# A two-layer attention kernel: first projection in another order, second layer's weights loaded behind all sends, output pieces interleaved, and GpSimd adding the squares of three pieces

## The chip, the cores and the metric

The kernel runs on the eight NeuronCores of one Trainium2 chip. The metric is the time of one execution on the device in microseconds (us), which is that of the slowest core. Cores 0 to 3 are one die, 4 to 7 the other. The engines of a core are TensorE (PE in the rows; its weight loads PEld), VectorE (DVE), ScalarE (ACT), GpSimd (POOL) and SyncE (SP), which here issues all DMAs.

## The reference

The input x has four images of 256 channels and 64x64 = 4096 positions. Two layers follow one another, each added to its input.

```
# layer 0: non-local attention on the group-normalized input (32 groups)
s     = gn(x) * sigmoid(mean * cfc0 + std * cfc1)          # a gate per channel
theta, phi, g = 128x256 projections of s, with biases
attn  = softmax(theta^T phi, over 4096 keys);  nl = g attn^T
x1    = x + s + out_w nl + out_b
# layer 1: linear attention, 8 heads of 32, on gn(x1)
q = softmax(q, within a head) * scale;  k = softmax(k, over positions);  v = v / n
context = k v^T per head;  out = context^T q
y     = w_out out + b_out;  y = (y - mean_c) / sqrt(var_c + eps) * g      # over channels
result = x1 + y
```

## The kernel before

Two cores share an image. The host rotates the image's positions for the second one, so that each core computes queries and output of the first 2048 of "its" positions, while layer 0 is computed in full on both. Positions are worked in eight blocks of 512 (CK). Products of 32-bit numbers go as three passes over a high part and a low part: ScalarE makes the high part (a rounding copy), VectorE or GpSimd the low part (the difference), and TensorE multiplies high by high, high by low and low by high.

Every engine has its program written out by hand, with semaphores between them, and works it in order. There is no planner; the constants of the classes say in which step s of the main loop something stands.

**Start of layer 0.** SP loads the eight blocks of x, then the parameters and the four weights. VectorE takes statistics of each block as it lands (`chunk_stats`, L65) and then runs the gate chain (`gate`, L775 to L813) with short turns to TensorE (L573) and ScalarE (L713 to L722). `ab` holds the scale and shift per channel that come out. ScalarE then scales the projection weights into high parts (L726), VectorE makes their low parts (L822). Meanwhile TensorE issues products whose result nobody reads (`keep_clock`, L72): six calls when the last block has landed and 18 behind the group product. Then come the projections `BEFORE` = phi 0, theta 0, phi 1, phi 2, with the bias sums (L444) behind phi 0.

**Main loop of layer 0.** 128 cells of 128 queries by 1024 keys. Cell n: TensorE computes scores, VectorE takes them out of PSUM with their maximum (L861), ScalarE exponentiates (L617), VectorE turns 32x32 squares (L871), and SP sends the cell in four DMAs of 128 KB through SBUF to its place as probabilities (L312). ScalarE makes high parts from these (`prob_high`, L670), GpSimd low parts (L409; VectorE for the last twelve, L900), and TensorE weighs g with them (L513, L515, L524). `weigh` (L892) on VectorE multiplies a finished unit by the inverse of its sum; for the last unit `out_high_half` (L690), `out_low_half` (L905), the output product (L561 to L566), the residual (L915) and its statistics (L918) follow. SP's `sync` loop issues in the order of the cells; behind the send of cell 125 (`WEIGHTS_AT`) it loads layer two's weights (L1118: 768 KB, L1119: 256 KB), then sends cells 126 and 127, and behind them reads back six blocks of x1 (L353). ScalarE splits layer two's weights in steps 139 and 141 (`SPLIT_AT`, L1355 to L1357), GpSimd makes their low parts (L1151).

**Layer 1.** VectorE forms the normalization of x1 from the statistics (L1496 to L1513), while TensorE issues unread products again (14 calls behind the last output half, 6 behind the group product). A loop over eight blocks i follows, the second half of the image first (`NOQ` = 4, from there on with q). VectorE normalizes block i+1 (`t_norm`, L1522), ScalarE makes its high part (`t_high`, L1367), GpSimd its low part (`t_low`, L1157), TensorE the k product (L1203), the q and v products (L1213) and the context (L1261). ScalarE's queue in block i: exponentials of k (L1384, each with a correction factor L1386), `t_high(i+1)`, copy of v (L1400), q's high part (L1411), exponential of q (L1406). VectorE's: maxima of k (L1542, L1545), `q_low`, `t_norm(i+1)`, `q_shift` (L1578, L1580), sums of q, the turning of k (L1566), the context's sum.

**Output.** Five pieces of 256, 512, 512, 512 and 256 positions. For piece i: TensorE's product (`y_prod`, L1287, two halves of the channels), ScalarE's squares (L1420), VectorE's sum of the two (`squares`, L1603), TensorE's mean over channels (`var`, L1272), ScalarE's inverse deviation (L1429, L1432), VectorE's `z_and_y` (L1610, L1616), SP's store. `var(i-1)` stands between the two halves of `y_prod(i)`:

```
for o in range(KT):
    if i > 0 and o == 1:
        var(i - 1)
```

## Time and profile before

| | |
|---|---|
| median of 3 runs | 573.5 us (573.15 to 574.11) |
| the profiled execution, own time | 574.52 us |
| its span (core 5, the slowest of eight) | 572.8 us |
| spans of the cores 0 to 7 | 570.1, 567.6, 570.3, 567.5, 569.6, 572.8, 570.8, 569.6 us |
| busy on core 5 | PE 533.7 us (93%), DVE 467.2, ACT 392.8, POOL 342.9 |

The page of the profile cuts the span into 40 slices of 14.3 us and gives the busy share of each engine in tenths, and the clock that TensorE was granted:

```profile
PE   0799999999999999999999999999998899999883
DVE  4655889989799889879879988988978689788556
ACT  4434688878868877887877887787886445444453
POOL 6440018788978978978888897898850223333000
PEclk9999999999999999999999999999999799999998
```

A 9 stands for 90% or more. TensorE is filled from the third slice to the 30th; slices 31 and 32 (from 430 to 458 us) are the seam between the layers, and the last three the output.

### The profile page before, as it was taken

Reading aid. Unit: us, or ns where it says so; the run is one execution under the profiler, and the core shown is the slowest. Engines: PE = TensorE matmul, PEld = TensorE weight load, DVE = VectorE, ACT = ScalarE, POOL = GpSimd, SP = SyncE. Lnnn points to the kernel's source line nnn. Section 1 sums busy time; section 2 is a strip of 40 time slices with the busy share of each in tenths; the row PEclk is TensorE's granted clock in tenths of the full one; section 3 lists DMA queues with packets and bytes.
Section 4 is the critical chain, followed back from the end, with each engine's and each line's share of the span. In section 5 each row is a group of like instructions: output and inputs, shape, how many; then the busy total and the mean of one; then the engine's idle time right before and its main releaser. Section 6 shows DMA issues by size and latency. Waiting matters only on the chain. (4 is left out here: it accounts for less than half of the span.)

```text
span 572.8 us, 9344 instructions; the slowest of 8 cores (567.5 to 572.8 us)
## 1 busy us (share of the span) xinstructions
PE 533.7 (93%) x3288; PEld 476.3 (83%) x3288; DVE 467.2 (82%) x737; ACT 392.8 (69%) x602; POOL 342.9 (60%) x193
## 2 busy tenths in 40 slices
PE   0799999999999999999999999999998899999883
PEld 0677888999999999989999998999998889887762
DVE  4655889989799889879879988988978689788556
ACT  4434688878868877887877887787886445444453
POOL 6440018788978978978888897898850223333000
PEclk9999999999999999999999999999999799999998
DMA  8300688898888879878978878887778705322103
GB/s 228 102 2 0 205 259 190 209 230 197 201 201 228 226 172 251 227 164 238 233 176 233 223 194 206 216 232 175 227 213 200 242 3 82 64 38 48 27 19 128
DMA packets 114479, 96.06 MB, mean 168 GB/s; under 512 B 38272, under 2 KB 105472, under 8 KB 114432
## 3 DMA queue, kind: packets, MB, share of 16 engines
q1 hardware_dynamic: 114432, 95.46, 65.2%
q8 instruction: 26, 0.43, 0.3%
q14 instruction: 21, 0.17, 0.1%
HBM read 16.26 MB, written 8.39 MB: 43 GB/s over the span
## 5 line engine op out<-in xcount | busy, mean ns | idle before, releaser
L409 POOL TENSOR_TENSOR pT<-pT,ph 128x1024 fp32r<-128x1024 f32 x92 | 221.1, 2411 | 87.4 <-ACT ph L670 87.2
L861 DVE TENSOR_SCALAR_CACHE_REDUCE cells<-psA 128x1024 f32<-128x1024 f32 x128 | 154.3, 1206 | 35.2 <-PE psA L428 30.5
L871 DVE STREAM_TRANSPOSE cells<-cells 128x1024 f32<-128x1024 f32 x128 | 158.3, 1237 | 3.5 <-ACT cells L617 3.5
L670 ACT ACTIVATE ph<-pT 128x1024 fp32r<-128x1024 f32 x104 | 110.3, 1060 | 59.6 <-PE psO L515 43.6
L617 ACT ACTIVATE cells<-cells,nm 128x1024 f32<-128x1024 f32 x128 | 145.8, 1139 | 3.5 <-DVE nm L866 3.4
L513 PE MATMUL psO<-ph,gT_h 128*128 128x256 f32 x512 | 129.9, 286 | 3.2 <-ACT ph L670 3.2
L515 PE MATMUL psO<-ph,gT_l 128*128 128x256 f32 x512 | 129.2, 285 | 0.0
L513 PEld LDWEIGHTS psO<-ph,gT_h 128*128 128x128 f32 x512 | 98.6, 193 | 8.0 <-ACT ph L670 3.4
L424 PE MATMUL psA<-phi_h,th 128*128 128x512 f32 x256 | 103.2, 403 | 1.5 <-DVE phi_l L828 0.9
L515 PEld LDWEIGHTS psO<-ph,gT_l 128*128 128x128 f32 x512 | 98.6, 192 | 4.5
L428 PE MATMUL psA<-phi_l,th 128*128 128x512 f32 x256 | 100.5, 393 | 0.0
L425 PE MATMUL psA<-phi_h,th 128*128 128x512 f32 x256 | 100.0, 391 | 0.0
L524 PE MATMUL psO<-pT,gT_h 128*128 128x256 f32 x512 | 84.4, 287 | 0.0
L524 PEld LDWEIGHTS psO<-pT,gT_h 128*128 128x128 f32 x512 | 71.5, 192 | 0.0
L405 POOL TENSOR_TENSOR pT<-pT,ph 128x512 fp32r<-128x512 f32 x48 | 61.0, 1301 | 6.7 <-ACT ph L667 5.9
L428 PEld LDWEIGHTS psA<-phi_l,th 128*128 128x128 f32 x256 | 48.0, 188 | 11.4
L424 PEld LDWEIGHTS psA<-phi_h,th 128*128 128x128 f32 x256 | 48.1, 188 | 9.5 <-DVE phi_l L828 1.9
L425 PEld LDWEIGHTS psA<-phi_h,th 128*128 128x128 f32 x256 | 48.6, 190 | 6.1
L667 ACT ACTIVATE ph<-pT 128x512 fp32r<-128x512 f32 x48 | 27.7, 625 | 10.8 <-PE psO L515 9.0
L1157 POOL TENSOR_TENSOR l_t_l<-l_tf,l_t_h 128x1024 fp32r<-128x1024 f32 x7 | 16.7, 2389 | 26.7 <-ACT l_t_h L1367 26.7
L1163 POOL TENSOR_TENSOR l_qs<-l_qs,l_rq 128x512 f32<-128x512 f32 x8 | 8.4, 1049 | 30.5 <-DVE l_rq L1589 30.5
L384 POOL TENSOR_TENSOR x_l<-cells,x_h 128x1024 fp32r<-128x1024 f32 x8 | 18.7, 2363 | 12.6 <-DVE w_l L822 8.1
(200 smaller groups left out, 778.2 us busy)
## 6 DMA issues: line engine op xcount, KB each, us to landing
pT<-cells SPq DMA_DIRECT2D x512, 128.0 KB, 2.7
cells<-in_x SPq DMA_DIRECT2D x8, 512.0 KB, 10.1
xr<-in_x SPq DMA_DIRECT2D x7, 512.0 KB, 5.2
l_kT<-l_ke SPq DMA_DIRECT2D x28, 128.0 KB, 3.1
th_d<-th_out SPq DMA_DIRECT2D x6, 512.0 KB, 3.9
th<-th_d SPq DMA_DIRECT2D x6, 512.0 KB, 5.1
x_d<-xr SPq DMA_DIRECT2D x6, 512.0 KB, 4.0
l_xs<-x_d SPq DMA_DIRECT2D x6, 512.0 KB, 8.8
```

Of the source, the lines that this page charges most:

```text
L405: ins = pool.tensor_tensor(p, p.bitcast(F32), high.bitcast(F32), ALU.subtract)
L409: ins = pool.tensor_tensor(p, p.bitcast(F32), high.bitcast(F32), ALU.subtract)
L424: pe.matmul(out, lh, rh, start=start, stop=False)
L425: pe.matmul(out, ll, rh, start=False, stop=False)
L428: return pe.matmul(out, lh, rl, start=False, stop=stop)
L513: pe.matmul(psO[:, u % 2, 0:UNIT], self.gT_h[:, kt, :], self.ph[:, m % 2, i, :], start=(kt == 0), stop=False)
L515: ins = pe.matmul(psO[:, u % 2, 0:UNIT], self.gT_l[:, kt, :], self.ph[:, m % 2, i, :], start=False, stop=False)
L524: ins = pe.matmul(psO[:, u % 2, 0:UNIT], self.gT_h[:, kt, :], self.turned(u, kt), start=False, stop=(kt == L // P - 1))
L617: act.activation(self.cell(n), self.cell(n), ACT.Exp, bias=self.nm[:, r:r + 1], accum_out=self.den[:, u % 2, t, c:c + 1]).then_inc(self.ex ...
L670: ins = act.activation(self.ph[:, m % 2, :, :].rearrange("p k (a q) -> p a k q", q=QB), self.turned(u, at).bitcast(F32), ACT.Copy)
L861: ts_(self.cell(n), self.score_tile(n), 1.0, None, ALU.mult, ALU.max, accum_out=self.mx[:, r % 2, c:c + 1]).then_inc(self.evaced, 1)
L871: dve.transpose(self.cell(n), self.cell(n)).then_inc(self.flipped, 1)
```

## The change

The diff follows in full in all that the prediction speaks of; declarations are left out. It sets the bias sums ahead of the first projection and shortens `keep_clock` in four places, moves the wait for the first weights inside the gate chain, loads the last block of x in two halves, moves `load_weights` behind the send of cell 127, lets ScalarE normalize blocks 6 and 7 of layer 1 (`t_norm` in `act`), and in the output sets `var(i-1)` behind `y_prod(i)`, moves the last turn of q and gives GpSimd the sums of squares of pieces 1 to 3.

```diff
-    WEIGHTS_AT = CELLS - 3
-    SPLIT_AT = (139, 141)
+    SPLIT_AT = (140, 141)
...
+        for h in range(2):
+            at = slice(h * UNIT, (h + 1) * UNIT)
+            sp.dma_start(self.x_raw(NCK - 1)[:, :, at], x_v[:, :, tokens(NCK - 1)][:, :, at]).then_inc(self.x_halves[h], 16)
...
-            if n == self.WEIGHTS_AT:
-                for w in range(CELLS - self.RING, CELLS - self.RING + 2):
-                    sp.wait_ge(*self.sent(w))
-                load_weights()
...
+        for n in range(CELLS - self.RING, CELLS - self.RING + 2):
+            sp.wait_ge(*self.sent(n))
+        load_weights()
         sp.wait_ge(sh.scored, CELLS)
...
-        pe.wait_ge(self.x_piece[NCK - 1], 16)
+        pe.wait_ge(self.x_halves[0], 16)
         keep_clock(pe, psM[:, 0, 0:P], sh.grp[:], sh.ident[:], 6)
...
-        keep_clock(pe, psM[:, 0, 0:P], sh.grp[:], sh.ident[:], 18)
+        keep_clock(pe, psM[:, 0, 0:P], sh.grp[:], sh.ident[:], 11)
         pe.wait_ge(self.ab_ready, 1)
+        bias_sums()
         for what, c in self.BEFORE:
             projection(what, c)
-            if (what, c) == self.BEFORE[0]:
-                bias_sums()
...
-        keep_clock(pe, psO[:, 0, 0:P], sh.grp[:], sh.ident[:], 14)
+        keep_clock(pe, psO[:, 0, 0:P], sh.grp[:], sh.ident[:], 12)
...
-        act.wait_ge(self.ab_ready, 1)
+        act.wait_ge(self.step, self.STEPS)
+        act.wait_ge(self.w_loaded, 80)
...
             assert count[0] == self.R2
+            dve.wait_ge(self.w_loaded, 80)
             dve.wait_ge(self.root, 2)
...
+            ts_(self.ab[:, 2, :], self.ab[:, 0, :], 1.0, None, ALU.add)    # was ahead of the line for ab[:, 1, :]
...
-        for c in range(NCK):
+        for c in range(NCK - 1):
             dve.wait_ge(self.x_piece[c], 16)
             sh.chunk_stats(dve, c, self.x_raw(c)).then_inc(sh.stats, 1)
+        for h in range(2):
+            dve.wait_ge(self.x_halves[h], 16)
+            at = slice(h * UNIT, (h + 1) * UNIT)
+            ins = sh.chunk_stats(dve, NCK - 1 + h, self.x_raw(NCK - 1)[:, :, at])
+        ins.then_inc(sh.stats, 1)
         dve.wait_ge(sh.consts, N_CONSTS)
-        dve.wait_ge(self.w_loaded, 80)
...
+        for i in self.POOL_SQUARES:                                  # GpSimd, (1, 2, 3)
+            n = self.PIECES[i][1]
+            pool.wait_ge(self.sq_ready, i + 1)
+            pool.wait_ge(self.ss_ready, i)
+            if i >= 2:
+                pool.wait_ge(self.var_mm, i - 1)
+            pool.tensor_tensor(self.ssq[:, i % 2, 0:n], self.sqr[:, i % 2, 0, 0:n], self.sqr[:, i % 2, 1, 0:n],
+                               ALU.add).then_inc(self.ss_ready, 1)
...
             for o in range(KT):
-                if i > 0 and o == 1:
-                    var(i - 1)
+                if i == 1 and o == 1:
+                    var(0)
...
-        keep_clock(pe, ps[:, 0, 0:C], sh.grp[:], self.wf[:, 0, 0:C], 6)
+        keep_clock(pe, ps[:, 0, 0:C], sh.grp[:], self.wf[:, 0, 0:C], 4)
...
+            y_prod(i)
             if i == 1:
                 q_turn(self.LAST, 1)
-            y_prod(i)
+            if i > 1:
+                var(i - 1)
...
+        def t_norm(i):                                               # ScalarE
+            act.wait_ge(self.tl_ready, self.split(i - 1, 1))
+            for k in range(KT):
+                ins = act.activation(self.tf[:, k, :], self.xs[:, k, tokens(self.ORDER[i])], ACT.Identity,
+                                     scale=self.ab[:, 0, k:k + 1], bias=self.ab[:, 1, k:k + 1])
+            ins.then_inc(self.t_normed, 1)
...
             if self.NOQ < i < self.LAST:
+                t_norm(i + 1)
                 t_high(i + 1)
...
             if i == 1:
+                inverse_deviation(0)
+            square(i)
+            if i == 1:
                 q_high(self.LAST, 1)
-            if i > 0:
+            if i > 1:
                 inverse_deviation(i - 1)
-            square(i)
...
-            if self.NOQ < i < self.LAST:
-                t_norm(i + 1)
...
             if i == 1:
+                z_and_y(0)
+            if i not in self.POOL_SQUARES:
+                squares(i)
+            if i == 1:
                 q_low(self.LAST, 1)
-            squares(i)
-            if i > 0:
+            if i > 1:
                 z_and_y(i - 1)
```

## Rows read from the trace of the kernel before

**Rows 1.** Cores: span, mean granted clock of TensorE (all spans: table above).

```profile
core 5: 572.8 us, clock 0.989
```

**Rows 2.** Stretches of core 5: busy per engine (instructions), granted clock, DMA share, GB/s.

```profile
440.00:450.00 10.00, 6.81 (x40) 6.60 (x39) 8.42 (x13) 3.58 (x5) 0.00 (x0) 0.72 0.76 224
```

**Rows 3.** Groups by form: busy us, mean ns, idle before.

```profile
L918 DVE BATCH_NORM_STATS2 bst<-l_xs 128x6 f32<-128x256 f32 x4 | 1.5, 414 | 0.0
```

**Rows 4.** Time line of core 5, front: start us, us, engine, line, operation [idle before].

```profile
20.02 0.60 DVE L775 BATCH_NORM_AGGREGATE mv<-bst 128x2 f32<-128x48 f32 x2 [0.33 <-DMA wout_raw<-in_wout]
21.58 5.63 PE L72 MATMUL psM<-ident,grp 128*128 128x128 f32 x36
25.00 1.13 ACT L726 ACTIVATE w_h<-w_raw,ab 128x384 fp32r<-128x384 f32 x2 [0.77 <-DVE ab L813]
29.67 0.49 PE L434 MATMUL psM<-x_h,w_h 128*128 128x512 f32 x1
```

**Rows 5.** Time line of core 5, warming at the seam.

```profile
457.76 3.29 PE L72 MATMUL psO<-ident,grp 128*128 128x128 f32 x28
```

**Rows 6.** Time lines of core 5 at the seam (SP, ScalarE, TensorE, VectorE).

```profile
436.56 7.78 SPq L312 DMA_DIRECT2D pT<-cells  x8
...
444.02 1.06 ACT L670 ACTIVATE ph<-pT 128x1024 fp32r<-128x1024 f32 x1 [4.32 <-DMA pT<-cells]
...
445.13 0.58 PE L513 MATMUL psO<-ph,gT_h 128*128 128x256 f32 x1 [3.19 <-ACT ph L670]
...
456.04 0.41 DVE L892 TENSOR_TENSOR rb<-psO,rb 128x256 f32<-128x256 f32 x1
```

**Rows 7.** The same of core 1 (SP, VectorE).

```profile
434.67 7.03 SPq L312 DMA_DIRECT2D pT<-cells  x8
...
450.15 0.41 DVE L892 TENSOR_TENSOR rb<-psO,rb 128x256 f32<-128x256 f32 x1
```

**Rows 8.** DMA to landing: L1119 on cores 1 and 5, L353 on core 5.

```profile
DMA to landing us min/median/max: 4.9/4.9/4.9
...
DMA to landing us min/median/max: 7.0/7.0/7.0
...
DMA to landing us min/median/max: 6.4/8.8/10.1
```

**Rows 9.** GpSimd and VectorE of core 5 at 424 us, VectorE of core 1 at 451.

```profile
423.78 2.40 POOL L409 TENSOR_TENSOR pT<-pT,ph 128x1024 fp32r<-128x1024 f32 x1
...
424.57 2.69 DVE L900 TENSOR_TENSOR pT<-pT,ph 128x1024 fp32r<-128x1024 f32 x1 [2.31 <-ACT ph L670]
...
451.04 0.99 DVE L905 TENSOR_TENSOR nl_l<-rb,nl_h 128x256 fp32r<-128x256 f32 x1 [0.48 <-ACT nl_h L690]
```

**Rows 10.** Layer two on core 5: ScalarE's two-column-constant form, then block 5.

```profile
462.62 1.53 ACT L1373 ACTIVATE l_t_h<-l_xs,l_ab 128x512 fp32r<-128x512 f32 x2 [0.23 <-DVE l_ab L1513]
...
507.14 0.99 DVE L1522 TENSOR_SCALAR l_tf<-l_xs,l_ab 128x512 f32<-128x512 f32 x2
508.16 1.06 ACT L1367 ACTIVATE l_t_h<-l_tf 128x1024 fp32r<-128x1024 f32 x1 [0.64 <-DVE l_tf L1522]
509.80 0.69 DVE L1578 TENSOR_REDUCE l_rq<-l_ps 128x16 f32<-128x512 f32 x1 [1.67 <-issue]
519.14 0.99 DVE L1522 TENSOR_SCALAR l_tf<-l_xs,l_ab 128x512 f32<-128x512 f32 x2
```

**Rows 11.** Output on core 5: chain of waits (start us, us, what), then time line.

```profile
550.83 1.28 ACT l_sqr L1420 x2
552.13 0.70 DVE l_ssq L1603
552.88 1.13 PE l_ps L1272 x2
554.00 1.38 PE l_ps L1287 x6
...
569.34 0.88 DVE L1616 SCALAR_TENSOR_TENSOR l_xs<-l_z,pr,l_xs 128x256 f32<-128x256 f32 x2
```

More of the change, by code:

```diff
@@ L176, in __init__ @@
         self.psM = ctx.enter_context(nc.psum_tensor("psM", [P, 2, CK], F32))
-        self.x_piece = [sem(f"x_piece{c}") for c in range(NCK)]
+        self.x_piece = [sem(f"x_piece{c}") for c in range(NCK - 1)]
+        self.x_halves = [sem(f"x_halves{h}") for h in range(2)]
         self.w_loaded = sem("w_loaded")
@@ L288, in sync @@
         for c in range(NCK):
-            sp.dma_start(self.x_raw(c), x_v[:, :, tokens(c)]).then_inc(self.x_piece[c], 16)
+            if c < NCK - 1:
+                sp.dma_start(self.x_raw(c), x_v[:, :, tokens(c)]).then_inc(self.x_piece[c], 16)
+        for h in range(2):
+            at = slice(h * UNIT, (h + 1) * UNIT)
+            sp.dma_start(self.x_raw(NCK - 1)[:, :, at], x_v[:, :, tokens(NCK - 1)][:, :, at]).then_inc(self.x_halves[h], 16)
         sp.dma_start(sh.pr[:], par[:, :]).then_inc(self.w_loaded, 16)
@@ L709, in act @@
         for c in range(NCK):
-            act.wait_ge(self.x_piece[c], 16)
+            if c < NCK - 1:
+                act.wait_ge(self.x_piece[c], 16)
+            else:
+                for half in self.x_halves:
+                    act.wait_ge(half, 16)
             act.activation(self.x_h[c], self.x_raw(c), ACT.Copy).then_inc(self.xh_ready, 1)
@@ L774, in gate @@
             for k in range(KT):
-                ins = dve.bn_aggr(sh.mv[:, k, :], sh.bst[:, k, 0:NCK, :])
+                ins = dve.bn_aggr(sh.mv[:, k, :], sh.bst[:, k, :, :])
             link(ins)
@@ L811, in gate @@
             assert count[0] == self.STEPS
-            ts_(self.ab[:, 2, :], self.ab[:, 0, :], 1.0, None, ALU.add)
             stt(out=self.ab[:, 1, :], in0=gs[:, 0, :], scalar=-1.0, in1=self.ab[:, 0, :],
                 op0=ALU.mult, op1=ALU.mult).then_inc(self.ab_ready, 1)
+            ts_(self.ab[:, 2, :], self.ab[:, 0, :], 1.0, None, ALU.add)
         def fold_weights():
@@ L992 @@
     PIECES = [(0, CK // 2), (CK // 2, CK), (3 * CK // 2, CK), (5 * CK // 2, CK), (HALF - CK // 2, CK // 2)]
+    POOL_SQUARES = (1, 2, 3)
     ROOT = 4
@@ L1600, in squares @@
             dve.wait_ge(self.sq_ready, i + 1)
+            dve.wait_ge(self.ss_ready, i)
             if i >= 2:
```

## The prediction

> **What bounds the kernel now.** I read the cores first, then the busy time by stretches, then the time line of each stretch in which TensorE is not full, with the chain of waits as a check on the last one. The cores end between 567.5 and 572.8 us, and core 5, the profiled one, ends last [rows 1]. TensorE's row of the page shows 9 tenths or more in all slices from 43 to 440 us, so nothing there can be won by waits; only the two ends, the seam between the layers, and the second half of layer two have slack. At the seam core 5 shows 6.81 us of TensorE work in 10 us and a granted clock of 0.72 [rows 2]. The run of this profile took 574.52 us, 1.7 us around its span of 572.8, and stands 1.0 us above the median of 573.5 us.
>
> **Part 1, the front.** The gate chain waits 0.33 us for the last weight load before it aggregates; that wait moves behind the part that doesn't need it, where the load has long landed: -0.33 us. The last piece of x in two halves makes four statistics of 256 columns (414 ns each, less where one overlaps the next: 0.74 for two [rows 3]) out of two of 512 that ended at 19.69 and took 1.29: +0.2 us, at most 0.4. VectorE came from the piece before only 0.1 us ahead of the last, so the earlier landing of the first half gives nothing back. SP issues one more DMA, under a backlog of loads. The gate therefore gains about 0.1 us; bounds -0.3 to +0.3, the upper end if the halves load slower. What pays is the order on TensorE. Now 36 warming instructions end at 26.97 us, then come phi(0), the bias sums (1.45 us) and theta(0) at 29.67 [rows 3, 4]. ScalarE had the gate at 25.00 us, so TensorE and not the gate was late. With 11 calls in place of 18, 22 instructions are left. The 36 took 5.4 us, at pitches of 0.112 us (full clock: 28 in 3.1 us, [rows 5]) and twice that (lower clock), which is 12 slow and 24 fast; the 22 are then 12 slow and 10 fast, 3.8 us, and end at 25.3. Bias sums 1.45 and phi(0) 1.37 bring theta(0) to 28.1: **-1.5 us**. On cores where the clock rose earlier the gate becomes the limit at 24.8 us, and they gain about 1.0. Bounds: 0.6 (clock rises later) to 2.0 us (gate is the limit here). All behind it is a chain through a full TensorE, so the shift goes through to the seam. ScalarE's scaling of the weights starts 0.25 us sooner, and is not what phi waits for.
>
> **Part 2, the weights of layer two.** SP issues both loads between the sends of cells 125 and 126. The send of 126 starts at 436.56 us; ScalarE waits 4.32 us for it, until 444.02; TensorE idles 3.19 us, falls to its lower clock (1.2 of 2.4 GHz: 0.21 us a matmul of 256 columns, not 0.12), and the last weighing comes at 456.04, 19.5 us behind the issue [rows 6]. On core 1 it comes 15.5 us behind [rows 7], and there VectorE is the limit: from the flip of cell 127 to the last low part it runs without a gap. With the loads gone from ahead, every core should need 15.5: **-4.0 us** on core 5, 0 on core 1, and between them on the rest. What is late next: the flips of 126 and 127 are as before, and cell 127 lands about 9.2 us behind the first issue of 126, so no core gains below 15.5 by more than 0.3. The price is the loads' own lateness. They are issued 7.1 and 7.65 us behind the send of 126 (where core 1's eight issues end), and the second needs 4.9 us on core 1 and 7.0 on core 5 [rows 8], so the weights are there at 12.6 to 14.7. Two splits of about 1 us each follow on ScalarE, and queued behind them is the high half of the last weighed unit, due at 15.9: **+0.6 us** (0 to 1.5 by these latencies; the six loads of x1 issued right behind took up to 10.1, which would make +3.7). TensorE waits for that half, VectorE for TensorE. The output's low half on VectorE now meets GpSimd's six low parts of the weights, as it did on core 1 alone: 0.99 us there against 0.43 undisturbed [rows 9], **+0.5 us** (0 to 0.7, the length of one of them). Layer two's first matmul needs those low parts only some 9 us behind the last weighing, so their shift by about 4 us is hidden by the normalization; if the loads were 3 us later still, it would not be.
>
> **Part 3, warming at the seam.** 28 instructions take 3.29 us and hold the group product back until 460.89, with its input ready at 460.41; 24 give back 0.45 us. The six calls that follow become four, ahead of the first product, which then waits for the low part from VectorE and gains 0.15 beyond the shift: **-0.6 us** (-0.8 to 0) [rows 5].
>
> **Part 4, layer two's normalization on ScalarE.** The summary doesn't name it. Two blocks of x (two instructions each) go from VectorE (0.99 us together) to ScalarE. The question is where VectorE's time is short. It normalizes at 507.14, ScalarE makes the high part at 508.16 and the copy of v behind it, and VectorE, idle for 1.67 us, goes on with q's maximum at 509.80; the same rows stand 12.0 us later [rows 10]. So the freed microsecond falls in a stretch in which VectorE waits for that copy. On ScalarE the two instructions take 1.53 us (same shape, scale and bias from columns) and start when it has finished its exponentials, at 507.45, so the high part starts at 509.0, not 508.16. Behind it in ScalarE's queue stand the copy of v and q's high half; for them wait VectorE's q chain and GpSimd's low part, and for that TensorE, which starts the next k product 0.2 us behind GpSimd even now. +0.83 us, and twice, as VectorE runs from q's maximum to the next block's k maximum without a gap: **+1.65 us**. Bounds: -2.0 (VectorE's two microseconds count in full) to +2.5 (TensorE slips too).
>
> **Part 5, the output.** Now each piece of 512 runs a loop of 4.6 us: square 1.28, sum of squares 0.69, mean over channels 1.12, half a product 1.38 [rows 11], since the next piece's second half stands behind the mean of this one. After the change the product of piece 1 starts with the end of that of piece 0 (545.82) instead of behind the last turn of q (547.35), and each mean stands behind the whole next product. Walking it with the durations of the trace and 1.05 us for an addition on GpSimd (its 512-column product of two operands): products of pieces 1 to 4 end at 549.4, 552.6, 556.3 and 558.6; ScalarE squares piece 3 until 557.6 and has its inverse deviation of piece 1 at 555.3, of piece 2 at 559.0; VectorE then runs 2.82 us for each of pieces 1 and 2, 0.43 for the squares of piece 4, 2.77 and 1.75 for pieces 3 and 4, and ends at 566.8 where it ended at 570.22: **-3.4 us**. The sum on GpSimd is off this path: at 1.3 us (its dearest of this width) nothing moves, at 2.4 us 0.7. Bounds -4.0 to -1.3 (all three additions stall VectorE for 1.05 at most, less the slack).
>
> **Sum for core 5**: -1.5 -4.0 +0.6 +0.5 -0.6 +1.65 -3.4 = -6.75, so 566.05. Core 1, which has nothing to win at the seam: -1.0 +0.4 +0.5 -0.6 +1.65 -3.4 = -2.45 from 567.6, so 565.15. The cores come together, and one of the rest may be slowest by 0.3: 566.4, which is 6.4 us off the span. Taken from the median: 573.5 - 6.4 = **567.1 us**.
>
> **A rule against the change.** With GpSimd in its own instruction from 423.78 to 426.18, VectorE's subtraction of two SBUF tensors at 424.57 took 2.69 us instead of 1.22, ending 1.1 us behind GpSimd's end [rows 9]. The Trainium skill, SBUF — State Buffer, "Who interferes with whom", says that a VectorE instruction with two SBUF inputs and a GpSimd one that reads SBUF exclude each other for a whole instruction; by that rule, and the trace agrees, an addition moved to GpSimd isn't free where VectorE's last step (both inputs in SBUF) runs. By the rule the addition of piece 3 starts 0.4 us later and the sum stays; if all three collide in the worst order it is the third rival.
>
> **The rivals.**
> - *Late weights* (0.14): the pair lands like the later loads of x1, 10.1 us behind issue, and ScalarE holds the last half 3.1 us more: 570.2. For it: all eight cores load at once, and cores later in time had the longer latencies. Against: the pair is first in its queue.
> - *VectorE was the limit in layer two* (0.12): part 4 gives 2.0 instead of costing 1.65: 563.4. For it: it runs without a gap for 10.3 of 12.0 us. Against: the gap of 1.67 is at the very place that is freed.
> - *GpSimd's additions block VectorE* (0.10): the output gains 1.3 only: 569.2. For it: [rows 9]. Against: VectorE is idle, or reads PSUM, at two of the three.
> - *The sends are slow by themselves* (0.07): the move does little for the slowest core, seam -1 in place of -4: 570.1. Against: on core 1, where the loads had landed 3.5 us sooner, the same sends cost no time at the end [rows 7, 8].
> - *Slower* (0.05): the weights share the DMA engines evenly with the six loads of x1 issued right behind, 4 MB at some 300 GB/s, 14 us and 2 of start; they are there 23 us behind the send of 126, ScalarE's half comes at 25 in place of 16.5, and with TensorE idle that long the clock falls as above (2.3 us at half rate): 567.1 + 8.5 = 575.6, a little more with the clock. It decides from a latency of about 13.5 us for the second load. Against: in the front eight loads of x landed one behind the other, and x1's latencies rise from 6.4 to 10.1 in the order of issue. The Trainium skill, DMA: Bandwidth & Descriptors, "Two DMAs through the same engine are not ordered", says that descriptors start in order in one queue of one engine and that nothing orders the 16 engines; by it the weights are served first for the most part.
>
> **How the numbers follow.** The forecast has 0.52, its own range 565.3 to 568.8 from the bounds above. For 8 in 10 the range goes from the second rival to just above late weights: 563.3 to 571.2. This kernel's measurement tells 0.2% (1.1 us) from no change: faster takes all but the slower case and part of the upper tails, 0.89; same 0.05; slower 0.06.
>
> **What would show it.** Theta(0) near 28.1 us with the bias sums ahead of phi(0). No DMA wait over 1 us on ScalarE at the seam, the clock there back at 1.00, the last weighing 15.5 us behind the send of 126 on every core. ScalarE's wait for the weights ahead of the last half. The step of layer two at 12.8 us in place of 12.0, TensorE's wait for GpSimd's low part at 1 us. The output part with no wait of TensorE for the sum of squares, VectorE without a gap in its last 8 us. The forecast is wrong if the loads of the weights take over 9 us or the step of layer two falls below 12.0.

## The result, and the profile after

The changed kernel takes **589.38 us** (587.98 to 589.78), against 573.81 beside it: ratio 1.028 [1.025, 1.031], slower. The prediction said 567.1, faster. The same kernel ran again on three other chips, and where its cores had the full clock it took 0.996, 0.995 and 0.9985 of the time before; the last of these (0.997 to 1.000) is hardly a gain. So two things are to be explained: 16 us lost on the first chip, and a gain that is 2.8 us at best where 6.4 were forecast. Executions at 594 to 632 us, with two to four cores slowed further than those below, came with the kernel before too (9 of 111), and are in no comparison of times that follows.

The cores of the changed kernel's profile, with span and mean granted clock (answering [rows 1]):

```profile
core 0: 567.2 us, clock 0.996
core 1: 570.9 us, clock 0.993
...
core 4: 584.3 us, clock 0.943
...
core 7: 586.3 us, clock 0.946
die 0 (median of its cores): 568.6 us, clock 0.994
die 1 (median of its cores): 584.2 us, clock 0.944
```

Half of the chip behaves as forecast in kind, the other half ends 15.6 us later. The same kernel by stretches, first core 0, then core 4. The columns are stretch, its length, busy time and count of TensorE's matmuls, the same of its weight loads, VectorE, ScalarE and GpSimd, then the granted clock, DMA share and GB/s:

```profile
100.00:200.00 100.00, 100.00 (x642) 90.94 (x641) 89.07 (x134) 82.29 (x125) 86.17 (x45) 1.00 0.82 211
```

```profile
32.00:34.00 2.00, 1.72 (x7) 1.15 (x6) 1.37 (x2) 0.69 (x1) 1.92 (x3) 0.84 0.00 0
34.00:36.00 2.00, 2.00 (x9) 1.68 (x8) 1.34 (x3) 0.00 (x0) 0.18 (x1) 0.81 0.00 0
...
100.00:200.00 100.00, 100.00 (x575) 91.55 (x575) 80.80 (x120) 72.45 (x111) 75.12 (x40) 0.82 0.77 186
...
192.00:197.00 5.00, 5.00 (x32) 4.49 (x31) 3.85 (x6) 4.54 (x7) 3.43 (x2) 0.94 0.77 189
```

From about 32.5 to 33.5 us the granted clock of cores 4 to 7 is 0.81, and it is back at 1.00 at about 195. TensorE is as full as before (100 of 100 us), but gets through 575 matmuls where core 0 gets through 642, 10% fewer; 10% of 160 us is the 16 us. This isn't the lower clock that TensorE has after idling (half the rate: 0.21 us a matmul of 256 columns, not 0.12, in the prediction's part 2): the engine was full when it came. The four further executions have only a span and a mean clock for each core; by these (582 to 588 us, 0.94) it was cores 2 to 5, 4 to 7, 4 to 7 and 2 to 7. Cores come by pairs, and a group can take two from either die.

The Trainium skill, TensorE: Matmul & The Clock Gate, "Seeing it yourself", says that a peak-current limit takes a whole die to 13/16 of the clock once three of its cores run dense matmuls, and holds it there while the load lasts. The level agrees (0.81). The rest doesn't: pairs of cores are taken, and it ends at 195 us under a load that lasts to 440.

The other half shows the parts. The front on cores 1 and 2 (TensorE; start us, us, operation, count, and the idle time before it):

```profile
21.51 5.04 PE L72 MATMUL psM<-ident,grp 128*128 128x128 f32 x22
26.35 2.56 PE L447 MATMUL psA<-ab,w_raw 128*128 128x1 f32 x12
28.77 0.77 PE L437 MATMUL psO<-x_h,w_h 128*128 128x512 f32 x1
29.34 0.63 PE L438 MATMUL psO<-x_l,w_h 128*128 128x512 f32 x1
```

```profile
20.96 2.71 PE L72 MATMUL psM<-ident,grp 128*128 128x128 f32 x22
24.34 1.50 PE L447 MATMUL psA<-ab,w_raw 128*128 128x1 f32 x12 [0.66 <-DVE ab L820]
25.70 0.48 PE L437 MATMUL psO<-x_h,w_h 128*128 128x512 f32 x1
26.01 0.39 PE L438 MATMUL psO<-x_l,w_h 128*128 128x512 f32 x1
```

Core 2 has its clock early and then waits 0.66 us for the gate. On core 1 all 22 warming instructions, the bias sums and the first projections run at the lower level: 0.63 us a matmul, not 0.39. It starts phi(0) 3.1 us behind core 2. On both, the 24 wide matmuls of the first four projections then follow one another without a break. Theta(0), which the prediction had at 28.1 us, comes at 31.47 on core 1, the latest of the eight; before, the latest was 30.04 (core 2). First the changed kernel, then the one before:

```profile
31.47 0.63 PE L437 MATMUL psM<-x_h,w_h 128*128 128x512 f32 x1
```

```profile
30.04 0.48 PE L434 MATMUL psM<-x_h,w_h 128*128 128x512 f32 x1
```

The seam on core 3, weights late, and on core 0 (answering [rows 6, 7]):

```profile
443.70 0.48 SPq L1132 DMA_DIRECT2D l_wo<-in_wo  x1
...
452.18 0.42 ACT L1378 ACTIVATE l_wh<-l_wf 128x256 fp32r<-128x256 f32 x1 [4.30 <-DMA l_wo<-in_wo]
...
454.49 0.39 PE L564 MATMUL psM<-nl_h,wout_h 128*128 128x256 f32 x1 [2.77 <-ACT nl_h L692]
...
455.44 4.47 PE L72 MATMUL psO<-ident,grp 128*128 128x128 f32 x24
459.74 0.28 PE L1314 MATMUL l_ps<-me,grp 128*128 128x4 f32 x2
...
462.44 0.47 PE L1224 MATMUL l_ps<-l_t_h,l_wh 128*128 128x512 f32 x1
```

```profile
448.94 0.42 ACT L1378 ACTIVATE l_wh<-l_wf 128x256 fp32r<-128x256 f32 x1 [1.02 <-DMA l_wo<-in_wo]
...
453.59 2.84 PE L72 MATMUL psO<-ident,grp 128*128 128x128 f32 x24
...
459.07 0.47 PE L1224 MATMUL l_ps<-l_t_h,l_wh 128*128 128x512 f32 x1
```

On core 3 the last load lands 8.5 us behind its issue (5.1 on core 0). ScalarE waits 4.30 us for it with the last high half queued behind, TensorE idles 2.77 us, its clock falls, and the warming that follows takes 4.47 us in place of 2.84. Layer two's first product is 3.4 us later than on core 0, though VectorE's last weighing started at the same time on both (451.46 and 451.70).

Layer two on core 0, ScalarE and VectorE (answering [rows 10]):

```profile
503.25 1.51 ACT L1389 ACTIVATE l_tf<-l_xs,l_ab 128x512 f32<-128x512 f32 x2
504.80 1.06 ACT L1397 ACTIVATE l_t_h<-l_tf 128x1024 fp32r<-128x1024 f32 x1
505.76 0.58 ACT L1430 ACTIVATE l_vT<-l_ps 128x512 f32<-128x512 f32 x1
```

```profile
506.44 0.69 DVE L1611 TENSOR_REDUCE l_rq<-l_ps 128x16 f32<-128x512 f32 x1 [3.39 <-issue]
...
519.26 0.69 DVE L1611 TENSOR_REDUCE l_rq<-l_ps 128x16 f32<-128x512 f32 x1 [3.39 <-issue]
```

The step is 12.82 us, where it was 12.0, and VectorE's gap has grown from 1.67 to 3.39 us: it holds what was taken from it. TensorE waits 0.97 us for GpSimd's low part ahead of the k product, where it waited 0.22. The output on core 0, VectorE and GpSimd (answering [rows 11]):

```profile
538.35 0.17 DVE L1700 RECIPROCAL l_rden<-l_acc 128x2 f32<-128x2 f32 x1
...
552.75 1.41 DVE L1644 SCALAR_TENSOR_TENSOR l_z<-l_ps,l_bc,l_rstd 128x512 f32<-128x512 f32 x2 [3.28 <-ACT l_rstd L1462]
...
563.16 0.88 DVE L1650 SCALAR_TENSOR_TENSOR l_xs<-l_z,pr,l_xs 128x256 f32<-128x256 f32 x2
```

```profile
548.35 1.29 POOL L1203 TENSOR_TENSOR l_ssq<-l_sqr 128x512 f32<-128x512 f32 x1 [4.01 <-ACT l_sqr L1450]
...
555.17 1.58 POOL L1203 TENSOR_TENSOR l_ssq<-l_sqr 128x512 f32<-128x512 f32 x1 [2.33 <-ACT l_sqr L1450]
```

The same start of the output in the kernel before, core 5:

```profile
540.89 0.17 DVE L1668 RECIPROCAL l_rden<-l_acc 128x2 f32<-128x2 f32 x1
```

From the reciprocal of the denominators to the end are 25.7 us, where before it was 29.3 (core 5: 540.89 to 570.22). The output part gives 3.6 us.

### The profile page after: what moved, and what is told of

It is laid out like the page before. It is cut to its first block, busy times and chain, and to the rows that moved or that the text cites. A ratio compares the mean times of both kernels' runs of the same rounds, so it can differ in the third digit from the quotient of the medians.

```text
span 586.3 us, 9307 instructions; the slowest of 8 cores (566.0 to 586.3 us)
## 1 busy us (share of the span) xinstructions
PE 548.8 (94%) x3266; PEld 489.5 (84%) x3266; DVE 465.1 (79%) x732; ACT 395.0 (67%) x606; POOL 346.5 (59%) x196
## 4 chain that ended last, share of the span: by engine, by line
PE 79%; DVE 10%; DMA 4%; issue 3%; ACT 2%; SPq 1%; DVEq 0%; ACTq 0%
PE psA L427 11%; PE psA L431 11%; PE psA L428 11%; PE psO L518 10%; PE psO L516 10%; PE psO L527 10%; DMA cells<-in_x 2%; DVE l_nm L1578 2%; PE l_ps L1308 1%; DMA l_wo<-in_wo 1%; PE psO L437 1%; PE psO L441 1%; PE psO L438 1%; DVE l_kmax L1575 1%; PE l_ps L1234 1%
## 5 line engine op out<-in xcount | busy, mean ns | idle before, releaser
L516 PE MATMUL psO<-ph,gT_h 128*128 128x256 f32 x512 | 131.6, 289 | 1.8 <-ACT ph L672 1.8
L518 PE MATMUL psO<-ph,gT_l 128*128 128x256 f32 x512 | 131.0, 288 | 0.0
L427 PE MATMUL psA<-phi_h,th 128*128 128x512 f32 x256 | 106.7, 417 | 0.2 <-DVE phi_l L836 0.2
L516 PEld LDWEIGHTS psO<-ph,gT_h 128*128 128x128 f32 x512 | 100.9, 197 | 6.9 <-ACT ph L672 2.3
L518 PEld LDWEIGHTS psO<-ph,gT_l 128*128 128x128 f32 x512 | 100.9, 197 | 4.6
L431 PE MATMUL psA<-phi_l,th 128*128 128x512 f32 x256 | 104.1, 407 | 0.0
L428 PE MATMUL psA<-phi_h,th 128*128 128x512 f32 x256 | 103.9, 406 | 0.0
L527 PEld LDWEIGHTS psO<-pT,gT_h 128*128 128x128 f32 x512 | 72.7, 197 | 0.0
L431 PEld LDWEIGHTS psA<-phi_l,th 128*128 128x128 f32 x256 | 50.9, 199 | 11.4
L427 PEld LDWEIGHTS psA<-phi_h,th 128*128 128x128 f32 x256 | 50.8, 199 | 8.3 <-DVE phi_l L836 1.4
L428 PEld LDWEIGHTS psA<-phi_h,th 128*128 128x128 f32 x256 | 51.3, 200 | 6.2
```

Source lines behind the costliest of these rows:

```text
L427: pe.matmul(out, lh, rh, start=start, stop=False)
L428: pe.matmul(out, ll, rh, start=False, stop=False)
L431: return pe.matmul(out, lh, rl, start=False, stop=stop)
L516: pe.matmul(psO[:, u % 2, 0:UNIT], self.gT_h[:, kt, :], self.ph[:, m % 2, i, :], start=(kt == 0), stop=False)
L518: ins = pe.matmul(psO[:, u % 2, 0:UNIT], self.gT_l[:, kt, :], self.ph[:, m % 2, i, :], start=False, stop=False)
L527: ins = pe.matmul(psO[:, u % 2, 0:UNIT], self.gT_h[:, kt, :], self.turned(u, kt), start=False, stop=(kt == L // P - 1))
```

## The experiments

Theory: the front edits bring the 0.81 stretch, and the rest of the change is worth what its parts are worth by themselves. Rival: the chip or the hour brought it, whatever the order. Ratios and times are of executions in which all cores had the full clock, the ratios against the kernel before on the same chip. The chip of the result is called chip 1, those of the experiments 2 to 5.

**Chip 2: four fronts.** The whole front undone:

```diff
-        keep_clock(pe, psM[:, 0, 0:P], sh.grp[:], sh.ident[:], 11)
+        keep_clock(pe, psM[:, 0, 0:P], sh.grp[:], sh.ident[:], 18)
         pe.wait_ge(self.ab_ready, 1)
-        bias_sums()
         for what, c in self.BEFORE:
             projection(what, c)
+            if (what, c) == self.BEFORE[0]:
+                bias_sums()
...
```

> The change with its whole front put back as before: last piece of x in one, 18 warming calls, the bias sums behind phi(0), the gate chain's wait for the last weight load ahead of the chain, the weights scaled behind both gate vectors. Seam, layer two and output stay changed. Theory (front): in every execution of the changed kernel one group of four cores or more runs from about 32 to 192 us at a granted clock of 0.81, and the only edits ahead of 32 us are these; so the clock stays at 1.00 on all cores, the 16 us are not lost, and the sum of the other parts is left: -4.0 at the seam for the slowest core, +1.1 and -0.6 there, +1.65 in layer two, -3.65 in the output, or 568.5 us (566.5 to 570.5), ratio 0.991. Rival (the reduced clock has nothing to do with the kernel's front: it goes with the chip that was drawn, or with some other edit, such as the memory layout): about 588 us, ratio 1.027, with 0.81 in the same place.

Measured 571.66 us, ratio 0.9965 [0.995, 0.998]; 9 executions, 570.4 to 572.7, none with 0.81. The clock is as the theory had it, but the time is 3 us above its 568.5: the rest of the change gains less than its parts were thought to. The front alone, on the kernel before (the edits above the other way round, with the halves and the gate's waits):

> The kernel before with the front edits alone: halves of the last piece, 11 warming calls, bias sums ahead of phi(0), the gate's wait moved. Theory (front): this alone brings the granted clock of 0.81 from about 32 us on four cores or more; against the 573.5 us of before some 16 us are lost and up to 1 is won: 588 to 591 us, ratio 1.027 to 1.031. Rival (another part of the change brings it, or the chip drawn): 572 to 574 us, ratio 0.998 to 1.001, clock 1.00 through the attention.

Measured in two heaps; the executions sorted by time, and the cores of the long ones:

```
571.36 571.63 571.87 573.49 573.96 574.28
587.40 587.74 588.14 588.42      cores 6, 7 at clock 0.94
588.68                           cores 0, 1
589.68                           cores 2, 3
```

Six of 12 show it, on one pair of cores each. The front is enough to bring it; the seam, layer two and the output aren't needed. In the order in which they are recorded the six are the fifth execution and the last five in a row, so they may not be independent draws. The faster heap stands at ratio 0.998 [0.996, 1.000]. Then the change with one line of its front put back, 18 calls (11 to 18 in keep_clock above), or the bias sums behind phi(0) (the last four lines above):

> The change with 18 warming calls (36 instructions) in place of 11 ahead of the first projection; halves, bias sums ahead of phi(0) and the gate's order stay changed. Theory A (the shorter warming is the trigger: TensorE comes to the full load from a lower clock and with a jump): the clock stays 1.00 and the time is some 569.5 us (567 to 571), ratio 0.993. Theory B (the trigger is the order of bias sums and phi(0), or the earlier gate): the 0.81 stretch stays, 588 to 590 us, ratio 1.027.

> The change with its 11 warming calls, but the bias sums behind phi(0) as before. Theory A (the shorter warming is the trigger): the 0.81 stretch stays, 588 to 590 us, ratio 1.027. Theory B (the bias sums ahead of phi(0) are the trigger, with 22 narrow matmuls giving TensorE a thin stretch just ahead of the dense one): the clock stays 1.00 and the time is some 567.5 us (565 to 570), ratio 0.990.

With 18 calls 572.8 us (ratio 0.999), with the bias sums behind 571.61 (0.9965), and of 10 executions each none at 587 to 590. Both theories named one edit as the trigger, and both fell: with either edit taken back it wasn't seen. On this chip it took the short warming and the bias sums ahead together. The whole change didn't run here, so the two are compared with the front alone.

**Chip 3: the change itself.**

> The changed kernel once more, on the chip and in the company of the experiments. Theory (the order with the bias sums ahead of phi(0), with 11 warming calls, gives a high chance of the 0.81 clock in any execution; the front alone showed it in 6 of 12 executions, on one pair of cores each): most executions at 587 to 590 us with two to six cores at a mean clock of 0.94, the others at 571 to 572 us. Rival (the five executions of the changed kernel fell on a chip or an hour that limited its cores whatever the order): 571 to 572 us in nearly all, ratio 0.996.

Measured 571.4 us, ratio 0.996 [0.994, 0.997]; one of 12 executions at 589.1 (cores 6 and 7), so here the rival was nearer. Its profile has three cores (2, 4, 7) that run as core 1 above; core 7:

```profile
21.59 5.04 PE L72 MATMUL psM<-ident,grp 128*128 128x128 f32 x22
26.43 2.56 PE L447 MATMUL psA<-ab,w_raw 128*128 128x1 f32 x12
28.85 0.77 PE L437 MATMUL psO<-x_h,w_h 128*128 128x512 f32 x1
```

They end at 571.4 to 572.4 us, the other five at 565.4 to 568.0: with 11 calls and the bias sums ahead, a core whose clock rises late is the slowest. To ask for the unbroken run by itself, the bias sums were computed twice, ahead of phi(0) and, with their signal, behind it:

```diff
         bias_sums()
         for what, c in self.BEFORE:
             projection(what, c)
+            if (what, c) == self.BEFORE[0]:
+                bias_sums().then_inc(self.bias_mm, 1)
```

> The change with the bias sums computed twice: ahead of phi(0), where nobody waits for them, and again behind phi(0), as before, with their signal. So TensorE keeps the thin stretch ahead of the first projection, but the 24 wide matmuls of phi(0) and theta(0) that the change runs in one piece (5.7 us) fall apart again into 6, some 1.4 us of thin ones, and 18. Theory A (the unbroken run is what draws the lower clock): clock 1.00 in nearly all executions, 572 to 573.5 us, 1.4 us above the kernel with the bias sums behind phi(0), ratio 0.999. Theory B (it is the thin stretch just ahead of the first wide matmul): 587 to 590 us in half of the executions or more.

Measured 575.8 us (eight executions, 571.6 to 579.4), ratio 1.003 [1.000, 1.006]: no execution of 10 at 587 to 590, but on a chip where the change had one of 12 that says little, and single cores at 575 to 578 us make it slower than the 1.4 us it adds, for a reason that wasn't looked for. It decides nothing.

**The parts that the prediction priced.** On the change with the bias sums behind phi(0), the loads put back (WEIGHTS_AT = CELLS - 3, load_weights in the loop of sends, and with it SPLIT_AT = (139, 141)), and the normalization put back:

```diff
             if self.NOQ < i < self.LAST:                # ScalarE
-                t_norm(i + 1)
                 t_high(i + 1)
...
+            if self.NOQ < i < self.LAST:                # VectorE
+                t_norm(i + 1)
             if self.NOQ <= i < self.LAST:
                 q_shift(i, 0)
```

> The change with the bias sums behind phi(0) (571.6 us, clock 1.00), and the loads of layer two's weights back between the sends of cells 125 and 126. Theory 1 (what the earlier last weighing wins on the slowest core is taken back there by ScalarE's wait for the late weights, 3 to 5 us on the slower cores; the aggregation starts at 457.7 us at the latest against 459.3 before): 571.6 to 573 us, +0.0 to +1.4 for the loads put back. Theory 2 (the terms of the prediction, -4.0 and +0.6 on the slowest core): 574.5 to 575.5 us.

> The change with the bias sums behind phi(0) (571.6 us), and layer two's normalization of the next block back on VectorE, beside the high part. Theory 1 (it sits in a gap of VectorE there, and on ScalarE delays the copy of v and the high half of q; the step was 12.8 us in place of 12.0 on the trace of the changed kernel): 1.65 us less, 569.9 us (569.5 to 570.5), the step at 12.0 us. Theory 2 (VectorE is the limit of layer two and the longer step has another cause): 571.6 to 573.6 us.

With the loads back 569.9 us, ratio 0.9935 [0.992, 0.995]: less than either theory said. The move of the loads, forecast at -3.4 us, costs. The kernel with the bias sums behind phi(0) ran on other chips (0.9965 and 0.9975), but the traces say the same: with the loads late, layer two's first product comes at 457.8 to 462.6 us over the eight cores, with the loads back at 457.6 to 460.8. With the normalization back 570.6 us, 0.9946 [0.993, 0.996], between the two theories and nearer the first. Its slowest core (568.9 us; the others 566.0 at most) is one whose ScalarE waits 4.37 us for the weights.

**Chip 4: all three back, the output alone, the loads sooner still.**

> Three parts of the change taken back together: the bias sums behind phi(0), layer two's weights between the sends of cells 125 and 126, the next block's normalization on VectorE; kept are the 11 warming calls with the halves and the gate's order, the shorter warming at the seam and the output part. Theory (each of the three costs by itself: the weights' place 1.2 us against the kernel with the bias sums behind, the normalization 1.0, as the two kernels before showed): 569.0 us (568.3 to 569.6), ratio 0.991 to 0.992, under both kernels. Rival (with the weights back the seam's slowest core is the limit, and the faster layer two shows only in part): 569.9 us, no better than with the weights back alone.

Measured **568.5 us, ratio 0.990** [0.988, 0.992], as the theory had it; the step of layer two is 12.01 us again:

```profile
503.89 1.06 ACT L1400 ACTIVATE l_t_h<-l_tf 128x1024 fp32r<-128x1024 f32 x1 [0.64 <-DVE l_tf L1557]
...
515.90 1.06 ACT L1400 ACTIVATE l_t_h<-l_tf 128x1024 fp32r<-128x1024 f32 x1 [0.64 <-DVE l_tf L1557]
```

> As the kernel before it in this call, but the loads of layer two's weights one cell sooner, behind the send of cell 124. Theory (the 4.3 us that ScalarE waited for cell 126 were the loads ahead of it; issued one cell sooner they delay cell 125, which has more slack, and the weights are there in time): 568.3 us (567.5 to 569.3), -0.7, ScalarE's longest DMA wait at the seam under 2.5 us. Rival (the wait for the sends of cells 120 and 121 holds SP's queue, or the loads cost cell 125 what they cost 126): 569 to 571 us.

Measured 569.79 us, 0.993: the rival. The loads cost cell 125 what they had cost 126; core 4, SP's issues and ScalarE's wait:

```profile
430.49 0.49 SPq L1135 DMA_DIRECT2D l_wo<-in_wo  x1
431.03 14.75 SPq L317 DMA_DIRECT2D pT<-cells  x12
```

```profile
439.47 2.00 ACT L675 ACTIVATE ph<-pT 128x1024 fp32r<-128x1024 f32 x2 [4.24 <-DMA pT<-cells]
```

> The kernel before with the output part alone: pieces overlapped, GpSimd adding the squares of pieces 1 to 3. Theory (the stretch from rden to the end was 3.6 us shorter on the trace of the changed kernel, and nothing ahead of it is touched): 570.2 us (569.8 to 570.8), ratio 0.9935. Rival (the additions on GpSimd take back 2 us by blocking VectorE): 572 us, ratio 0.9965.

Measured 570.20 us, ratio 0.993 [0.992, 0.995], -3.8 us: the theory. And the change beside them:

> The changed kernel a third time, with other kernels beside it on a chip drawn anew. Theory 1 (each execution draws the 0.81 stretch with a chance that the order with 24 wide matmuls in one piece raises, and that differs from chip to chip): some executions at 587 to 590 us, none or hardly any such of the three kernels beside it, the rest at 570 to 574 us. Theory 2 (the stretch was bound to the first chip or hour): none at 587 to 590, all at 570 to 574 us, ratio 0.996.

571.01 us, 0.995 [0.994, 0.997], six executions, none with 0.81: the second theory's case. On this chip taking the three parts back is worth 2.5 us (571.01 to 568.5).

**Chip 5: the order or the chip.**

> The changed kernel on a further chip. Theory 1 (the order of the front raises the chance of the 0.81 stretch on chips that are near their limit): on such a chip a third of the executions or more at 587 to 590 us, together with the front alone beside it, while the kernel with the bias sums behind phi(0) has hardly any; on another chip none in any of the three. Theory 2 (the chip or the hour alone): all three kernels of this call show it in like shares.

> The kernel before with the front edits alone, again. Theory 1: 587 to 590 us in a share like that of the whole change beside it, else 571.5 to 573.5 us; the later edits have no part in the 0.81 stretch. Theory 2 (chip or hour alone): the same share as the kernel with the bias sums behind phi(0).

> The change with the bias sums behind phi(0), again. Theory 1: no execution or one at 587 to 590 us, whatever the two kernels beside it show; 571 to 572 us. Theory 2: 587 to 590 us as often as they do.

The change 573.1 us (0.9985), the front alone 573.0 (0.999), with the bias sums behind 572.8 (0.9975, of 13 executions none at 587 to 590). Of 24 with the changed front one was at 589.4 (cores 2 and 3). Too few to tell the theories apart here. All executions of this study, and those that show the stretch by the sign that the result's five had (587 to 590 us, the slowed cores at a mean clock of 0.94; only the result's own trace shows the level of 0.81):

```
                          chip 1   chip 2   chip 3   chip 4   chip 5
the change                5 of 5     -      1 of 12  0 of 6   0 of 12
front edits alone           -      6 of 12    -        -      1 of 12
all the other variants      -      0 of 29  0 of 22  0 of 27  0 of 19
the kernel before         0 of 4   0 of 33  0 of 23  0 of 22  0 of 29
```

(Chip 1 is that of the result; it wasn't recorded and may be one of the others.) 13 of 59 with the changed front, none of 208 without. The zero needs a caution. Two of the executions of the kernel before that are otherwise set aside (608.45 us on chip 2, 606.84 on chip 4) have one pair of cores at 583 to 584 us and a clock of 0.94, the very sign, beside a pair that is slower still; one with the changed front (606.99 on chip 5) has the like. No trace was kept of them. Counted in, it is 14 of 59 against 2 of 208. So the front raises the chance from about nothing, and the chip seems to set how far: from all executions to none. **Neither the theory nor its rival was right alone.**

**Eleven or eighteen calls**, in the version with the three parts back, on two chips:

> The best version so far (568.5 us: bias sums behind phi(0), weights between the sends of 125 and 126, normalization on VectorE), with 18 warming calls in place of 11. Theory (11 calls let phi(0) start up to 1.3 us sooner, and the front loses nothing by it when a break follows phi(0)): 569.3 us, +0.8. Rival (on the slowest core the first projections wait for the clock or the gate anyway): 568.5 us, no difference.

> The best version (bias sums behind phi(0), weights between the sends of 125 and 126, normalization on VectorE, 11 warming calls) once more, beside its twin with 18 calls. Theory (the earlier phi(0) is worth something on the slowest core): 568.5 to 570 us by the chip, 0.8 us under the twin. Rival (the number of calls changes nothing, the chips differed): no difference to the twin.

> The twin with 18 warming calls. Theory: 0.8 us above the kernel beside it. Rival: the same time, within 0.3 us.

With 18 calls 570.5 us (0.9936) on chip 5; side by side on chip 4 568.15 us (0.9903 [0.989, 0.992]) with 11 and 570.55 (0.9944 [0.993, 0.996]) with 18. The shorter warming is worth 2.4 us here, three times what the theory had; the rival (no difference) fell. With the weights late it showed nothing: on chip 2 the kernel with 11 calls and the bias sums behind took 571.61 us, the one with its whole front undone 571.66. In the version with 11 the cores end within 2.5 us of one another:

```profile
core 3: 563.8 us, clock 0.994
core 4: 565.8 us, clock 0.995
core 5: 563.3 us, clock 0.994
```

## Why the prediction was wrong, step by step

- **Front, -1.5 us (bounds 0.6 to 2.0 of gain).** The step that failed: "All behind it is a chain through a full TensorE, so the shift goes through to the seam." It took the clock for given once TensorE is full. On chip 1 four or more cores ran at 0.81 for 160 us and lost 16, which no row of before showed and no rival named. Where that stayed away the front alone gave 1.1 and 0.4 us (ratios 0.998 and 0.999), at the lower bound or under it. That is the second assumption, "22 are then 12 slow and 10 fast". When the clock rises differs by core, at about 21 us on core 2 and 34 on core 1 of the result, and on core 1 all 22, the bias sums and 12 projections were slow. The order makes this worse, a price that the prediction had at nothing: with the bias sums ahead such late cores ran 12 wide matmuls at the lower level (one core of the result, one of the front alone, three on chip 3), with phi(0) ahead of them at most two, in the traces of six such kernels with 11 calls. So theta(0) came 1.4 us later than before on the latest core (31.47 against 30.04), not 1.5 sooner.
- **Weights behind all sends, -4.0 and +0.6 us.** It was argued from core 5's 4.32 us wait. The wait for cell 126 fell to 1.98 us on core 0 and 1.76 on core 3 (under 1 was expected), the clock stayed at 1.00 up to 450 us, and the last weighing came alike on both: that half was right. The term "+0.6 (0 to 1.5)" was the mis-sized one: the second load took 5.1 to 8.5 us over the eight cores (4.9 and 7.0 were taken), ScalarE waited 1.0 to 4.3 us for it, and on core 3 the lower clock followed, as [rows 2] had shown it for another wait. The rival of late weights had the mechanism, at +3.1; core 3 lies 3.4 behind core 0. What the early weighing won, this took back: by the traces layer two's first product on the latest core is 1.8 us later with the loads behind than with them back (462.6 against 460.8). Putting the loads back gained 1.4 us on the same chip against the whole change (0.9935 against 0.996, with the bias sums moved too), and 1.7 and 2.3 against the kernel on other chips that differs in the place of the loads alone.
- **Low half on VectorE, +0.5.** 0.60 us on core 0 and 0.57 on core 3, against 0.42 for the unit before: 0.2 us.
- **Seam warming, -0.6.** From the aggregation to layer two's first product 3.95 us on core 0 (455.12 to 459.07), 4.66 on core 5 before: -0.7, right. (The diff shortens `keep_clock` in three places, not four.) Where the clock had fallen the 24 instructions cost 1.6 us more. The aggregation on core 0 after, then aggregation and product on core 5 before:

```profile
455.12 0.66 DVE L1529 BATCH_NORM_AGGREGATE mv<-bst 128x2 f32<-128x54 f32 x2
```

```profile
459.30 0.66 DVE L1496 BATCH_NORM_AGGREGATE mv<-bst 128x2 f32<-128x54 f32 x2
...
463.96 0.58 PE L1203 MATMUL l_ps<-l_t_h,l_wh 128*128 128x512 f32 x1
```

- **Normalization on ScalarE, +1.65.** Mechanism and step as forecast, 12.82 us against 12.8, the gap of VectorE wider. In whole times it is 1.1 us with late weights (0.9965 to 0.9946) and 2.0 without (0.9935 to 0.990), both between unlike chips; the two enclose the term.
- **Output, -3.4.** 3.6 us on the trace, 3.8 by the kernel with this part alone. Right, though GpSimd's additions took 1.29 us and 1.58, not 1.05. They didn't hold VectorE up: the third addition (555.17) starts inside a step of VectorE with both inputs in SBUF, from 554.20, that took 1.41 us (1.42 before); the addition is the one that took 1.58. The prediction's rule against the change had it 0.4 us late, and its sum unmoved.

With full clock the parts measured add up to -3.8 (output), -0.7 (seam warming), +1.4 to +2 (loads), +1.65 (normalization), -1.1 to -0.4 (front), -1.3 to -2.6 us; the change gave -2.4, -2.8 and -0.9 us on chips 3, 4 and 5. That is 571.0 to 573.1 us, still 4 to 6 above the forecast; the loads' place, forecast at -3.4, is about 5 of it. The parts add up only roughly, as the time is that of whichever core is slowest.

Two readings in the prediction are a little off and change no term: TensorE's row shows 9 tenths or more only up to 430 us, not 440, and core 1's loads landed 4.1 us sooner than core 5's (4.9 us from 433.0, 7.0 from 435.0), not 3.5.

## What to carry to other kernels

Measure a change of the first dense stretch on more than one chip, and read span and clock of every core: an edit worth a microsecond can raise the chance that half the chip runs the next 160 us at 0.81. A transfer moved behind the others is late for its own user; price what waits behind that user, and what the idle time does to the clock. Thin instructions set ahead of wide ones cost most on the core whose clock is still low. A stall cured on the slowest core must be checked on the others, where the cure may be all that is left.

## What the runs showed of the hardware that was not expected

- A granted clock of 0.81 from about 32.5 to 195 us, under an even load that runs on to 440: traced on four cores in one execution. By the mean clock of 0.94 it was two, four or six cores, always whole pairs (0 and 1, 2 and 3, and so on). A pair can have it while the other pair of its die stays above 0.99.
- It costs 10% of the matmuls, not 19%: 575 against 642 in 100 us. A matmul of 512 columns follows the one before after 0.26 us instead of 0.23.
- It never came by itself (0 of 208, with the caution above) where TensorE's first wide matmuls fell apart into 6, 1.4 us of thin ones and 18, or where 36 warming instructions stood ahead. Why it comes, and whether the unbroken run or the thin stretch ahead of it acts, stays open: the kernel made for it ran on a chip that hardly showed the stretch.
- With the weights' load behind all sends, its 256 KB needed 7.1 us or more on six of eight cores in the kernel with the bias sums behind phi(0) (chip 5, 4.8 to 8.8), and 5.3 to 7.3 us in the version with the loads back.
